# Last quantised stage: second weight prepared in the expert stage, first rows in the transport stage, passes spread over three engines, output in four groups

**Trace summary.** One profiled execution on the slowest core, in us unless ns is written; L12 is line 12 of the kernel. 1 busy time (PEld: TensorE's weight loads), 2 busy tenths in 40 slices (PEclk: granted clock), 3 DMA queues, 4 the chain that ended last, 5 costly groups with the idle time before them and its releaser, 6 DMA issues.

```text
span 1388.4 us, 41363 instructions
## 1 busy us (share of the span) xinstructions
PE 1074.2 (77%) x17997; PEld 849.5 (61%) x18016; DVE 823.3 (59%) x2086; ACT 498.0 (36%) x1062; POOL 239.7 (17%) x249
## 2 busy tenths in 40 slices
PE   6999999988999996629999508379988898863350
PEld 3666666656777775526777307378888888752130
DVE  4555565545777666524444337246777877647686
ACT  2444444444566643223444204312344321241220
POOL 3300000335000000270000271333333330000000
PEclk9999999999999998559999858569888989655565
DMA  7400000222100000231111120000000000000001
GB/s 241 133 25 25 25 25 25 77 60 83 53 2 2 2 2 12 72 112 47 49 53 53 45 73 0 1 3 4 4 4 4 4 4 4 3 1 0 0 0 45
DMA packets 33351, 47.83 MB, mean 34 GB/s; under 512 B 5187, under 2 KB 26134, under 8 KB 33046
## 3 DMA queue, kind: packets, MB, share of 16 engines
q1 hardware_dynamic: 30102, 38.89, 9.6%
q0 software_dynamic: 3072, 6.30, 1.5%
HBM read 32.76 MB, written 12.41 MB: 33 GB/s over the span
## 4 chain that ended last, share of the span: by engine, by line
PE 58%; DVE 20%; ACT 7%; POOL 6%; issue 4%; SPq 3%; DMA 1%; ACTq 0%; DVEq 0%; POOLq 0%
PE ps L1218 9%; PE ps L783 6%; PE ps L1095 4%; PE ps L1120 4%; PE ps L890 3%; PE ps L788 3%; POOL rows_dram L696 2%; PE ps L1003 2%; PE ps L981 2%; POOL big L704 2%; PE ps L804 2%; PE ps L1268 2%; PE ps L959 2%; PE ps L1106 2%; PE ps L908 2%
## 5 line engine op out<-in xcount | busy, mean ns | idle before, releaser
L1218 PE MATMUL ps<-big 128*128 128x32 bf16 x7680 | 215.2, 180 | 41.5 <-DVE big L2069 26.4
L1218 PEld LDWEIGHTS ps<-big 128*128 128x128 bf16 x7680 | 205.7, 99 | 51.7 <-DVE big L2069 29.8
L783 PE MATMUL ps<-big,consts 128*128 128x512 f32 x192 | 99.4, 644 | 11.1 <-DVE consts L1659 10.5
L1700 DVE TENSOR_REDUCE big<-ps 128x6 bf16<-128x1536 f32 x32 | 56.2, 1757 | 77.9 <-PE ps L804 77.9
L2057 DVE TENSOR_REDUCE big<-ps 128x24 f32<-128x48 f32 x160 | 32.8, 205 | 104.2 <-PE ps L1218 103.0
L717 POOL TENSOR_SCALAR_AFFINE_SELECT big<-big 128x1536 f32<-128x1536 f32 (+1 forms) x32 | 49.8, 1579 | 207.6 <-ACT big L1599 207.6
L1613 ACT ACTIVATE big<-big 128x128 f32<-128x128 f32 x192 | 56.9, 387 | 59.7 <-DVE big L2098 59.7
L1599 ACT ACTIVATE big<-ps,neg_reg 128x1536 bf16<-128x1536 f32 (+1 forms) x32 | 47.5, 1537 | 76.3 <-PE ps L1203 76.3
L1550 ACT ACTIVATE big<-ps 128x512 f32<-128x512 f32 x78 | 34.2, 488 | 106.3 <-PE ps L1095 106.3
L1822 DVE TENSOR_REDUCE big<-ps 128x12 bf16<-128x1536 f32 x32 | 56.2, 1757 | 23.0 <-PE ps L959 22.7
L2000 DVE TENSOR_REDUCE big<-ps 128x192 f32<-128x384 f32 x39 | 21.8, 558 | 80.0 <-PE ps L1120 80.0
(11 more groups left out here) (364 smaller groups left out, 2309.7 us busy)
## 6 DMA issues: line engine op xcount, KB each, us to landing
big<-x_dram SPq DMA_DIRECT2D x16, 384.0 KB, 3.4
rows_dram<-big SPq DMA_DIRECT2D x1, 3744.0 KB, 12.6
big<-rows_dram SPq DMA_DIRECT2D x39, 96.0 KB, 2.0
results_dram<-big SPq DMA_DIRECT2D x39, 96.0 KB, 1.6
big<-w_dram SPq DMA_DIRECT2D x12, 288.0 KB, 3.7
big<-w_dram SPq DMA_DIRECT2D x16, 192.0 KB, 4.0
consts<-packed_dram SPq DMA_DIRECT2D x1, 2443.0 KB, 11.0
big<-w_dram SPq DMA_DIRECT2D x4, 576.0 KB, 6.6
```

The source lines that it names most:

```text
L783: last = nc.tensor.matmul(o, qk_weights(w, c, j), xT[:, c, :], start=(c == 0), stop=(c == 1))
L1218: last = nc.tensor.matmul(sums_wide(g, k), kernel_part(i, part)[:, at:at + P], x, start=(part == 0), stop=(part == 1), skip_group_check=True)
L1700: nc.vector.tensor_reduce(f_mx[u % 2].rearrange("p (r n) -> p r n", r=GROUPS)[:, :, 0:2], ps[0][:, 0:3, :].rearrange("p r (a k) -> p r a k ...
```

**Timings so far.**

| what | value |
|---|---|
| device time, median of 3 runs | 1393.4 us (1390.5 to 1394.91) |
| profiled execution: its own time | 1390.13 us |
| profiled execution: span of the core | 1388.4 us, mean granted TensorE clock 0.838 |
| busy, share of the span | TensorE 77%, VectorE 59%, ScalarE 36%, GpSimd 17% |
| expert tiles: VectorE idle before its 39 sums of a tile (L2000), waiting for TensorE | 80.0 us in all |
| 1240 to 1260 us, busy | TensorE 9.51, VectorE 5.00, ScalarE 7.71, GpSimd 0.00 us |
| 1260 to 1360 us, busy | TensorE 38.95, VectorE 81.68, ScalarE 22.23, GpSimd 0.00 us |
| 1360 to 1389 us, busy | TensorE 0.95, VectorE 17.32, ScalarE 0.00, GpSimd 0.00 us; DMA 54 GB/s |
| one ScalarE pass over 1,536 elements a partition (L1599) | 1537 ns |
| one GpSimd select over 1,536 elements a partition (L717) | 1579 ns |

**Reference program.**

```python
def _L1_ffn_ref(x, w1, b1, w2, b2):                     # w1: (768, 192), w2: (192, 768)
    global_max_x = jnp.abs(x).max(axis=(0, 1))          # per column, over all rows
    max_weight = jnp.abs(w1).max(axis=0)
    cs = 2.0 ** round_ln(global_max_x ** 0.5 / max_weight ** 0.5)
    xq = fq_act_asym(x / cs[None, None, :])             # one scale from the global min and max
    h = jnp.einsum('bnc,hc->bnh', xq, fq_weight(w1 * cs[None, :])) + b1
    h = jax.nn.gelu(h, approximate=False)
    hq = fq_act_sym(h)                                  # one scale from the global max of |h|
    out = jnp.einsum('bnh,ch->bnc', hq, fq_weight(w2)) + b2
    return fq_act_asym(out)                             # one scale from the global min and max

h = _L0_tok_ref(x, ...)                                 # pooled window attention
h = h + _L0_attn_ref(_layernorm(h), ...)
h = h + _L0_ffn_ref(_layernorm(h), ...)                 # attention and 8 experts, 2 of them per row
h = h + _L1_attn_ref(_layernorm(h), ...)                # transport (Sinkhorn) attention
h = h + _L1_ffn_ref(_layernorm(h), w1, b1, w2, b2)
```

**Patch.** The block of the second weight (absolute maximum, scale, rounding, clipping) and the column maximum of the first weight are cut into pieces and put ahead of every second expert tile on VectorE; their transposes on TensorE follow the last tile. Batches 0 to 13 are normalised at the start of the last transport stage, and 0 to 11 are turned and copied there, with the maximum of their columns taken ahead of that stage's output; batches 14 and 15 follow. The range of the input is put together from an early and a late part. The scaling and first rounding of the input, of three quarters of the hidden rows and of the output go to ScalarE; the clipping stays on VectorE. The order of the first weight's scaling and the range is turned round. The hidden maximum is taken by pairs of 512 columns. The output is scaled, biased (on GpSimd), ranged, rounded and added in four groups of four batches, the addition of odd groups on GpSimd, and stored group by group in eight transfers. New buffers lie in `consts` and `big`, over what earlier blocks have left. The diff, cut to its core:

```diff
...
-            sp.wait_ge(sem("result"), 1)
-            for w in range(WINDOWS):
-                sp.dma_start(out.rearrange("b (q w) c -> w q b c", w=WINDOWS)[w],
-                             hs[w * WQ:(w + 1) * WQ, :, :]).then_inc(sem("stored"), 16)
-            sp.wait_ge(sem("stored"), 16 * WINDOWS)
+            for g in range(NG):
+                sp.wait_ge(sem("q_result_" + "dp"[g % 2]), g // 2 + 1)
+                for w in range(WINDOWS):
+                    sp.dma_start(out.rearrange("b (q w) c -> w q b c", w=WINDOWS)[w][:, 4 * g:4 * g + 4, :],
+                                 hs[w * WQ:(w + 1) * WQ, 4 * g:4 * g + 4, :]).then_inc(sem("stored"), 16)
+            sp.wait_ge(sem("stored"), 16 * WINDOWS * NG)
...
+                pool.wait_ge(sem("q_down_read"), g + 1)
+                nc.gpsimd.tensor_tensor(out_rows(g), out_rows(g), b2_row, ALU.add).then_inc(sem("q_biased"), 1)
+            for g in range(1, NG, 2):
+                pool.wait_ge(sem("q_out"), g + 1)
+                rows = hs[:, 4 * g:4 * g + 4, :]
+                nc.gpsimd.tensor_tensor(rows, rows, out_rows(g), ALU.add).then_inc(sem("q_result_p"), 1)
...
                     m_down(i - 1, experts.pop(i - 1))
+            pe.wait_ge(sem("m_y"), TILES)
+            pe.wait_ge(sem("q_wmax"), 2)
+            pe.wait_ge(sem("q_w2_quant"), 1)
+            wide = ps[0][:, 0:2, :].rearrange("p b n -> p (b n)").bitcast(BF16).rearrange("p (b n) -> p b n", b=2)
+            for c in range(2):
+                for m in range(HT):
+                    nc.tensor.transpose(wide[:, m // 3, (m % 3) * C + c * HC:(m % 3) * C + (c + 1) * HC],
+                                        w2_q[:, c, m * P:(m + 1) * P], identb[0:HC, 0:HC])
+            for c in range(2):
+                nc.tensor.transpose(ps[0][0:HC, 2, c * P:(c + 1) * P], wmax[:, c * HC:(c + 1) * HC], ident[:, :])
+            for c in range(2):
+                last = nc.tensor.matmul(ps[0][:, 3, c * HC:(c + 1) * HC], sw2b[:, c, :], ident[0:HC, 0:HC],
+                                        start=True, stop=True)
+            last.then_inc(sem("q_w2turned"), 1)
             l1_w, l1_pw = chunks("l1_w"), chunks("l1_pw")
...
+            def q_turned(t):
+                half, bank = (0, t // 2) if t < 8 else (1, t // 2 - 4) if t < 12 else (0, t // 2 - 6)
+                return ps[half][0:HC, bank, t % 2 * 2 * P:(t % 2 + 1) * 2 * P]
+            def q_turn(t):
+                pe.wait_ge(sem("q_xn"), t + 1)
+                if t >= 12:
+                    pe.wait_ge(sem("q_feat"), t // 2 - 5)
+                for c in range(2):
+                    last = nc.tensor.transpose(q_turned(t)[:, c * P:(c + 1) * P], q_xn[:, t, c * HC:(c + 1) * HC],
+                                               ident[:, :])
+                last.then_inc(sem("q_xturned"), 1)
...
             for stage in range(-1, L1_GROUPS + 3):
                 pre, post, done = group(stage + 1), group(stage - 2), group(stage - 3)
+                if stage == L1_GROUPS + 2:
+                    for t in range(12):
+                        q_turn(t)
...
-            pe_turn_all(pe, "q")
+            for t in range(12, B):
+                q_turn(t)
...
             for g in range(NG):
+                pe.wait_ge(sem("q_xq"), g // 2 + 1)
                 for m in range(HT):
...
-                if t >= 8:
-                    pe.wait_ge(sem("q_down_read"), t - 7)
+                if t >= 8 and t % 4 == 0:
+                    pe.wait_ge(sem("q_down_read"), t // 4 - 1)
...
+            def q_feat(k):
+                act.wait_ge(sem("q_xturned"), 2 * k + 2)
+                half, bank = (0, k) if k < 4 else (1, k - 4) if k < 6 else (0, k - 6)
+                rows = ps[half][0:HC, bank, :].rearrange("p (t c n) -> p c t n", t=2, c=2)
+                for c in range(2):
+                    last = nc.scalar.activation(featT[:, c, 2 * k * P:(2 * k + 2) * P].rearrange(
+                        "p (t n) -> p t n", t=2), rows[:, c], ACT.Copy)
+                last.then_inc(sem("q_feat"), 1)
...
                 pre, post, done = group(stage + 1), group(stage - 2), group(stage - 3)
+                if stage == L1_GROUPS + 2:
+                    for k in range(6):
+                        q_feat(k)
...
+            act.wait_ge(sem("q_xscale"), 1)
+            for half in range(2):
+                for c in range(2):
+                    rows = featT[:, c, half * 2 * TG:(half + 1) * 2 * TG]
+                    last = nc.scalar.activation(rows, rows, ACT.Identity, bias=round_b[A96], scale=small[A96, 18 + c:19 + c])
+                last.then_inc(sem("q_xrounded"), 1)
...
+            act.wait_ge(sem("q_hscale"), 1)
+            for g in range(1, NG):
+                part = gelu_out[:, :, g * TG:(g + 1) * TG]
+                nc.scalar.activation(part, part, ACT.Identity, bias=round_b[:, 0:1], scale=small[:, 71:72]).then_inc(
+                    sem("q_hrounded"), 1)
+            act.wait_ge(sem("q_oscale"), 1)
+            for g in range(NG):
+                rows = oq[:, 4 * g:4 * g + 4, :]
+                nc.scalar.activation(rows, rows, ACT.Identity, bias=round_b[:, 0:1], scale=small[:, 94:95]).then_inc(
+                    sem("q_orounded"), 1)
...
+            def second_weight(i):
+                if i in (4, 6):
+                    cols = slice((i - 4) // 2 * HC, (i - 2) // 2 * HC)
+                    absmax(wmax[:, cols], w1n[:, :, cols].rearrange("p m n -> p n m")).then_inc(sem("q_wmax"), 1)
+                if i in (8, 10):
+                    c = (i - 8) // 2
+                    link(absmax(s2[:, c:c + 1], w2n[:, c]))
+                if i == 12:
+                    link(nc.vector.tensor_scalar(s2, s2, 1.0 / 127.0, 1e-8, ALU.mult, ALU.max))
+                    link(nc.vector.reciprocal(r2, s2))
+                if i in (14, 16):
+                    c = (i - 14) // 2
+                    link(nc.vector.tensor_scalar(w2n[:, c], w2n[:, c], r2[:, c:c + 1], ROUND, ALU.mult, ALU.add))
+                if i in (18, 20):
+                    c = (i - 18) // 2
+                    link(nc.vector.tensor_scalar(w2n[:, c], w2n[:, c], ROUND, -128.0, ALU.subtract, ALU.max))
+                if i == 22:
+                    nc.vector.tensor_scalar(w2_q, w2n, 127.0, None, ALU.min)
+                    for c in range(2):
+                        last = nc.vector.tensor_scalar(sw2b[:, c, :], ones[A96, :], s2[:, c:c + 1], None, ALU.mult)
+                    last.then_inc(sem("q_w2_quant"), 1)
...
             for i in range(TILES + 1):
+                second_weight(i)
                 if i + 2 < TILES:
                     m_x(i + 2)
                 if 1 <= i:
                     m_y(i - 1)
                 if i < TILES:
                     m_lo(i)
+            dve.wait_ge(sem("q_w2turned"), 1)
+            wide = ps[0][:, 0:2, :].rearrange("p b n -> p (b n)").bitcast(BF16).rearrange("p (b n) -> p b n", b=2)
+            nc.vector.tensor_copy(wq2T.rearrange("p (b m) n -> p b (m n)", b=2), wide[:, :, 0:3 * C])
+            nc.vector.tensor_reduce(small[A96, 6:8], ps[0][A96, 2, 0:2 * P].rearrange("p (c n) -> p c n", c=2), X, ALU.max)
+            link(nc.vector.tensor_copy(sw2row[:, :], ps[0][:, 3, 0:C]))
...
+            def q_norm(lo, hi):
+                rows = slice(lo, hi)
+                dve.wait_ge(*after("n5_mv", hi))
+                for t in range(lo, hi):
+                    ins = nc.vector.bn_aggr(meanvar[:, t, :], allstats[:, t, :])
+                link(ins)
+                link(nc.vector.tensor_scalar(varp[:, rows], meanvar[:, rows, 1], LN_EPS, None, ALU.add))
+                for step in rsqrt_steps(rstd[:, rows], varp[:, rows], newton[:, rows]):
+                    link(step())
+                for t in range(lo, hi):
+                    nc.vector.tensor_scalar(q_xn[:, t, :], hs[:, t, :], meanvar[:, t, 0:1], rstd[:, t:t + 1],
+                                            ALU.subtract, ALU.mult).then_inc(sem("q_xn"), 1)
             for stage in range(-1, L1_GROUPS + 3):
                 post, done = group(stage - 2), group(stage - 3)
+                if stage == L1_GROUPS + 2:
+                    q_norm(0, 14)
                 for p in range(L1_STEPS):
+                    if stage == L1_GROUPS + 2 and p == 12:
+                        dve.wait_ge(sem("q_feat"), 6)
+                        nc.vector.tensor_reduce(q_parts[A96, 0:2], featT[:, :, 0:EARLY_ROWS], X, ALU.max)
...
-            rstd_all("n5")
-            normalize_all("q", hs)
-            A96 = slice(0, HC)
...
-            nc.vector.tensor_reduce(wmax, w1n.rearrange("p m n -> p n m"), X, ALU.max,
-                                    apply_absolute_value=True).then_inc(sem("q_wmax"), 1)
+            nc.vector.tensor_reduce(q_parts[A96, 4:6], featT[:, :, 0:EARLY_ROWS], X, ALU.min)
             dve.wait_ge(sem("q_feat"), B // 2)
-            nc.vector.tensor_reduce(hi2, featT[:, :, :], X, ALU.max)
```

(139 more changed lines are left out.)

13 lines of the change are left out of this document (2 added, 11 removed).

**Effect.** Run time went down by 2.6%.

| | before | after |
|---|---|---|
| device time, median | 1393.2 us (1390.5 to 1394.91, 4 runs) | 1356.2 us (1352.8 to 1361.55, 4 runs) |
| ratio after to before | | 0.9737, 95% interval 0.971 to 0.9765 |
| span of the profiled execution, its own time | 1388.4 us, 1390.13 us | 1359.6 us, 1361.55 us |
| busy, whole span: TensorE, VectorE, ScalarE, GpSimd | 1074.2, 823.3, 498.0, 239.7 us | 1071.8, 816.1, 514.6, 249.6 us |
| expert tiles, first to last sum of a tile | 637.67 to 785.65 us | 642.40 to 790.41 us |

What follows compares the result with a forecast made beforehand. The prediction took VectorE to bound the span from about 1258.6 us on; gains of 14, 2, 8 and 5 us sum to 29, less 1 us for handovers and expert-tile pieces: 1393.4 - 28 = 1365 us, range 1354 to 1378.

Steps and rivals of the forecast that it cites:

- The walk to the first product up: Up to the multiplication by the first weight: its start was to move from 1310.80 to about 1296.5 us, gaining 14 us.
- Half of the minimum pass: Ahead of the first product up: half of the 4.42 us minimum pass over the rows was to go.
- The last transport group, delayed by 3 us: Last transport stage: TensorE turns the early rows ahead of the last group's product, estimated to delay that group by 3 us.
- The pieces in the expert tiles: Expert tiles: pieces holding up TensorE, with early turns delaying transport, could give about 1400 us; slower by over 0.3%: chance 0.04.
- Hidden maximum: Before the hidden rounding: the last maximum, 3.35 us for 3,072 elements, was to shrink to a third, gaining 2 us.
- Rounding to output range: From hidden rounding to output range, 1334.98 to 1366.53 us before: ScalarE's share, bias and range were to gain 8 us.
- ScalarE's roundings, forecast as 3 us: Hidden rows: ScalarE does a quarter in about 3 us, so the roundings were to end some 3 us earlier.
- the bias and the range beside the products: Output, before its rounding: bias and range were to overlap the products, gaining about 5 us.
- The end: Store's issue to the span's end: 9.5 us was to shrink to about 4.5, the last group moving a quarter: 5 us.
- the first term: The stretch up to the first product up, forecast to gain 14 us.
- the third: The stretch from the hidden rounding to the output range, forecast to gain 8 us.
- the last: The stretch from the store's issue to the span's end, forecast to gain 5 us.

**Why the size was missed, and where the 37 us came from.**

The direction and the main cause were right. (z below is the start of VectorE's last product for the last transport group, at 1240.37 us of the profiled execution before and 1249.22 us after; the product up is the multiplication by the first weight.) **From z on, most of the time is a chain of VectorE's passes, and the change takes passes off that chain: into the idle time of the expert tiles, into VectorE's wait for the last transport group, and onto ScalarE.** The kernel got 37 us faster (1393.2 to 1356.2 us), and the stretch from z to the end shrank by 37.65 us, 148.03 to 110.38 us; of these VectorE was busy for 103.6 us before and 84.4 us after, so half of the gain is work gone from there and half is waiting that VectorE no longer does. With three parts put back together (the second weight's preparation, the early normalising and turning of rows, ScalarE's roundings) that stretch took 134.59 us, 24.2 us more; put back singly they cost 8.1, 8.7 and 7.8 us, 24.6 us together. The other 13.4 us have been read from timelines, not taken apart by runs. VectorE does not set the pace everywhere: GELU on ScalarE fills 16.2 us of the tail before and after.

- *The walk to the first product up, forecast as 14 us, gained 24.7 us: the term that was sized too small.* The parts were named rightly. The forecast moved the product from 1310.80 us to 1296.5 us but doesn't print the steps between, so where it lost 10.7 us is not on record. What fits is that the gains ahead of the input range were not carried on to what follows it. Measured from z, the reciprocal that opens the column scales (the step right behind the range) came at 38.22 us before and 28.45 us after, 9.8 us earlier; from there to the product it took 32.21 us before and 17.29 us after, 14.9 us less. The forecast is near the second part alone.
- *What the 24.7 us are made of.* Rows normalised and turned early gave 8.7 us. The column maximum's pass of 2.18 us left the tail but gave 1.0 us, since it had also filled a wait of 1.1 us for the copies of the rows (with all rows back behind the transport block and the column maximum still gone, the reciprocal came 37.19 us after z, against 38.22 us before). The second weight gave 7.0 us and ScalarE's input rounding 1.45 us. The input's halves gave about 4.4 us: before, six passes of 7.79 us stood ahead of the first product; with the rounding on VectorE and the halves kept, only 3.44 us did. About 2.1 us are left, which the forecast doesn't name: VectorE had waited 2.42 us for TensorE to turn both weights, and now the first weight is turned (1.52 us) beside the input's clipping, with no wait. The last two items are read from timelines; they had no run of their own.
- *Half of the minimum pass was to go: not one pass got shorter.* The minimum takes 3.34 and 1.20 us where it took 4.40 us (the 4.42 us in the forecast are the maximum's). Only the maximum over the early rows moved into the wait for the last transport group; some 1.5 us of the early minimum fill the wait for the late rows' copies.
- *The last transport group, delayed by 3 us.* Its output normalisation started 11.95 us after z instead of 10.17 us, 1.8 us later, and its last statistics 0.84 us later in the profiled execution. In two other executions with early rows, where TensorE was slower, these came 1.9 us later.
- *The pieces in the expert tiles, feared as the way to lose.* The 39 tiles took 148.0 us with them and 148.0 us without; VectorE's wait for TensorE there fell from 80.0 to 71.8 us. Idle time was used and none was created. A small cost between the tiles and z can't be excluded, since that code drifts by 10 us from one execution to the next.
- *Hidden maximum, 2 us:* 2.11 us. *Rounding to output range, 8 us:* 9.47 us. ScalarE's roundings, forecast as 3 us, gave 4.8 us of it, which came back when VectorE rounded again; the other 4.65 us, forecast as 5 us, are the bias and the range beside the products, which had no run of their own.
- *The end, 5 us: 1.4 us.* Storing group by group saves 5.7 us (3.8 against 9.5 us from the last addition to the end), much as forecast. GpSimd's additions of the odd groups, which the sum gave no price, took 3.0 us of it away: with all additions on VectorE the stretch was 17.48 us instead of 20.49 us. Rounding and adding were to take as long as before; in four groups they took 10.1 us instead of 9.0 us even without GpSimd, and handing the scale to ScalarE 0.2 us.

The misses partly cancelled: +10.7 us in the first term and +1.5 us in the third, -3.6 us in the last. That the time came out inside the range owes something to luck: without the loss at the end it would have been near 1352.6 us (an estimate, 1356.2 less 3.6), under the range's 1354.

**What to carry to other kernels.**

Walk a new timeline forward from one shared event, and carry every gain into all that follows; an instant taken from the old trace drops what was won ahead of it. Serial preparation that needs no late data was free in a stage where its engine waits for another, in pieces shorter than one of its waits (pieces of up to 1.4 us, waits of about 2 us, 80.0 us over 39 tiles); no run tried longer pieces. Ask of a pass what wait it fills before counting its whole length as a gain (2.18 us gone, 1.0 us won). A slower second engine pays where it runs beside the first (ScalarE, 2.94 us for a quarter against 1.81 us, gained 4.8 us up to the output range though VectorE waited 1.7 us for it) and not at the very end, where its last pass ends the chain (GpSimd, minus 3.0 us: 1.2 us up to the last addition's end, the rest behind it).

**What the runs showed of the hardware.**

- An addition on GpSimd took 1.80 us where VectorE's took 0.96 us, 1.9 times. The Trainium skill, GPSIMD Engine Reference, section 4.1 Engine selection, gives about 2 times for operations with two inputs; the trace agrees.
- A VectorE clipping pass that started 0.49 us into GpSimd's addition took 2.04 us instead of 0.68 us and ended 0.43 us behind it; with no addition on GpSimd, all such passes took 0.68 us. The Trainium skill, SBUF — State Buffer, section Who interferes with whom, says that GpSimd and some VectorE operations share a pair of ports and that the later one blocks until the first is through; the trace agrees in that the pass ended only behind the addition, though with 0.43 us of its 0.68 us, so not all of it waited.
- After the last transfer had landed, the end of the program took 1.9 us in each of the five profiles with GpSimd's addition last, and 0.2 us in the three others. What GpSimd still did then no row shows.
- Four transposes of the last group took 1.09 us before, at a granted clock of 0.50 of full speed (the 1.2 GHz level), and 0.64 us in the changed kernel at 1.00 (the 2.4 GHz level), where TensorE had just turned 12 batches. Of the five profiles with early rows three show 0.64 us and two 1.09 us, at 0.50 with the additions on VectorE: the gain doesn't come in every execution.
- The second half of the products down, 48 multiplications of 192 columns, took 4.12 us at a granted clock of 1.00 in the changed kernel, after 1.13 us in which TensorE idled, and 6.95 us at 0.58 with the roundings on VectorE, after 5.56 us. VectorE waited 0.71 and 0.27 us for the slower ones and not at all for the faster.
- In the five profiles whose code ahead of z is the same, z started between 1239.27 and 1249.22 us; from 800 us to z the granted clock was 0.78 in the earliest and 0.75 in the latest. The stretches behind z agree to about 1 us where the code is the same.
